# Step-major copies of the recurrent stage: 40 on ScalarE against 12 on GpSimd

**Profile.** How to read it: one execution, slowest core, us unless ns; L and a number is a source line. 1 busy time by engine, 2 the same in 40 slices (tenths; PEclk the granted TensorE clock), 3 DMA queues, 4 the chain that set the end, 5 groups by cost and what they waited for, 6 DMA issues and landing times.

```text
span 1035.9 us, 13392 instructions
## 1 busy us (share of the span) xinstructions
PE 928.0 (90%) x3987; PEld 606.9 (59%) x3987; DVE 615.2 (59%) x2155; ACT 603.3 (58%) x1520; POOL 159.2 (15%) x458
## 2 busy tenths in 40 slices
PE   3799867878888986999999999999999999999994
PEld 2555554455556664666888777885444466654442
DVE  5577766745668784477445797434544444544676
ACT  0456646736537773277644355535966688875556
POOL 0233333313333332000000000000000000000055
PEclk9799977867779896799999999999999999999998
DMA  9100000000000000000000000000000000000014
GB/s 257 49 1 1 0 1 1 1 1 1 1 1 2 1 1 1 1 1 1 1 1 1 1 2 1 1 1 0 1 1 0 1 0 1 1 0 1 0 41 122
DMA packets 14328, 12.99 MB, mean 13 GB/s; under 512 B 896, under 2 KB 11056, under 8 KB 14256
## 3 DMA queue, kind: packets, MB, share of 16 engines
q1 hardware_dynamic: 14018, 11.98, 4.1%
q10 hardware_dynamic: 238, 0.16, 0.1%
HBM read 7.89 MB, written 4.19 MB: 12 GB/s over the span
## 4 chain that ended last, share of the span: by engine, by line
PE 73%; DVE 16%; ACT 6%; issue 3%; DMA 1%; POOL 1%; ACTq 0%; DVEq 0%; POOLq 0%
PE bank L938 17%; PE bank L962 9%; PE bank L857 3%; PE bank L799 3%; PE bank L789 3%; PE bank L813 3%; PE bank L847 3%; PE bank L620 2%; PE bank L619 2%; PE bank L506 2%; PE bank L753 2%; PE bank L764 2%; PE bank L925 1%; PE bank L865 1%; PE bank L917 1%
## 5 line engine op out<-in xcount | busy, mean ns | idle before, releaser
L1409 ACT ACTIVATE hid_t<-bank,gate_b 128x512 f32<-128x512 f32 (+1 forms) x252 | 148.9, 630 | 48.9 <-PE bank L962 48.2
L1518 POOL TENSOR_SCALAR x<-x,perm 128x128 f32<-128x128 f32 x32 | 29.3, 928 | 592.7 <-DVE perm L2169 592.7
L962 PE MATMUL bank<-ms,w_t 128*128 128x512 f32 (+1 forms) x288 | 110.8, 528 | 0.1
L938 PE MATMUL bank<-hid_t,w_t 128*128 128x336 f32 (+1 forms) x296 | 106.6, 506 | 1.2 <-DVE x L2144 1.2
L938 PE MATMUL bank<-feat_t,w_t 128*128 128x512 f32 x208 | 93.1, 603 | 0.0
L938 PEld LDWEIGHTS bank<-hid_t,w_t 128*128 128x128 f32 x296 | 55.8, 190 | 46.2 <-issue 25.8
L962 PEld LDWEIGHTS bank<-ms,w_t 128*128 128x128 f32 x288 | 54.1, 190 | 48.1 <-issue 33.8
L938 PEld LDWEIGHTS bank<-feat_t,w_t 128*128 128x128 f32 x208 | 39.1, 189 | 51.0 <-issue 46.7
L1197 ACT ACTIVATE con<-bank,con 128x1 f32<-128x1 f32 x62 | 16.2, 261 | 89.3 <-PE bank L620 89.2
L1416 ACT ACTIVATE hid_t<-hid_t 128x512 f32<-128x512 f32 (+1 forms) x72 | 41.8, 581 | 34.9 <-DVE hid_t L2128 25.6
L1043 ACT ACTIVATE x<-x,perm 128x128 f32<-128x128 f32 x128 | 52.3, 482 | 2.6 <-DVE perm L1550 2.6
(11 more groups left out here) (420 smaller groups left out, 2121.7 us busy)
## 6 DMA issues: line engine op xcount, KB each, us to landing
out<-x SPq DMA_DIRECT2D x16, 256.0 KB, 3.0
con<-in_constants SPq DMA_DIRECT2D x1, 449.0 KB, 3.1
feat_t<-in_L_gnn_W SPq DMA_DIRECT2D x2, 128.0 KB, 3.6
e_int<-in_L_gnn_src ACTq DMA_DIRECT2D x1, 128.0 KB
l_w<-in_L_gnn_W SPq DMA_DIRECT2D x2, 64.0 KB
wg<-in_L_gnn_Wg SPq DMA_DIRECT2D x2, 64.0 KB
adj_n<-in_adj SPq DMA_DIRECT2D x1, 64.0 KB, 3.3
x<-in_x SPq DMA_DIRECT2D x4, 0.5 KB, 10.3
```

Source lines behind the costliest of these rows:

```text
L938: return mm(bank[4 * u + BANK_OF[g]][:, 0:w], w_t[:, WB_IH + 4 * (it.p - 1) + g, :], lstm_x(n), start=True, stop=(it.k == 0))
L962: mm(bank[4 * u + BANK_OF[g]][:, 0:w], w_t[:, WB_HH + 4 * (it.p - 1) + g, :], lstm_h_of(it.chain)[:, 0:w], start=False, stop=True).then_in ...
L1409: f(dst[:, 0:w], bank[4 * u + BANK_OF[g]][:, 0:w], ACT.Tanh if g == G_G else ACT.Sigmoid, bias=gate_b[:, 4 * (it.p - 1) + g:4 * (it.p - 1) ...
```

**Timings so far.**

| what | value |
|---|---|
| time, median of 3 runs | 1037.89 us (1037.68 to 1038.09) |
| time of the profiled execution | 1037.68 us |
| its span | 1035.9 us |
| TensorE matmul busy (PE) | 928.0 us, 90% |
| VectorE busy (DVE) | 615.2 us, 59% |
| ScalarE busy (ACT) | 603.3 us, 58% |
| GpSimd busy (POOL) | 159.2 us, 15% |
| chain that ended last | PE 73%, DVE 16%, ACT 6% |

**Task.**

```python
def _lstm_last(Wih, Whh, bih, bhh, xs):
    bias = bih + bhh
    def step(carry, x_t):
        h, c = carry
        g = x_t @ Wih.T + h @ Whh.T + bias
        i, f, gg, o = jnp.split(g, 4, axis=-1)
        c = jax.nn.sigmoid(f) * c + jax.nn.sigmoid(i) * jnp.tanh(gg)
        h = jax.nn.sigmoid(o) * jnp.tanh(c)
        return ((h, c), None)
...
for p in range(1, MAX_SKIP + 1):
    nw = Tv // p
    wins = h[:, :nw * p, :].reshape(Bv * nw, p, Hd)
    last = _lstm_last(Wih[p - 1], Whh[p - 1], bih[p - 1], bhh[p - 1], wins)
    idx = jnp.arange(nw) * p + (p - 1)
    h = h.at[:, idx, :].set(last.reshape(Bv, nw, Hd))
```

**Change tried.** ScalarE's 40 copies (24 in pass 3, 16 in pass 4), with the table that placed them, are taken out. GpSimd makes one copy for each group of batches, all steps at once: 8 in pass 3 (1008 elements a partition) and 4 in pass 4 (2048 elements), through four-dimensional access patterns, in order, each behind the last item of the pass before that feeds it. TensorE's wait counts groups and not single steps.

```diff
@@ def lstm_gates(n):
-                        pe.wait_ge(s["lstm_turned"], STEP_MAJOR_DONE[it.p, it.chain])
+                        pe.wait_ge(s["lstm_turned"], (it.p - 3) * B // BATCHES[3] + it.chain + 1)
@@ ScalarE
-            def lstm_step_major(p, g, k):
-                nb, nw = BATCHES[p], P // p
-                act.wait_ge(s["lstm_h"], fed_by(p, g) + 1)
-                f(turned[:, g * nb * P + k * nb * nw:g * nb * P + (k + 1) * nb * nw].rearrange("q (a n) -> q a n", a=nb),
-                  feat_t[:, g * nb:(g + 1) * nb, k:k + (nw - 1) * p + 1:p], ACT.Copy).then_inc(s["lstm_turned"], 1)
-
@@ def lstm():
                     lstm_gate_acts(n)
                     lstm_tanh(n)
-                    for p, g, k in STEP_MAJOR_AT.get(n, ()):
-                        lstm_step_major(p, g, k)
@@ GpSimd
+            for p in range(3, SKIPS + 1):
+                nb, nw = BATCHES[p], P // p
+                for g in range(B // nb):
+                    feeding = [LAST_OF[p - 1, c] for c in range(g * nb // BATCHES[p - 1], (g + 1) * nb // BATCHES[p - 1])]
+                    pool.wait_ge(s["lstm_h"], max(feeding) + 1)
+                    pool.tensor_copy(
+                        turned[:, g * nb * P:g * nb * P + nb * nw * p].rearrange("q (k a n) -> q k a n", k=p, a=nb),
+                        feat_t[:, g * nb:(g + 1) * nb, 0:nw * p].rearrange("q a (n k) -> q k a n", k=p))\
+                        .then_inc(s["lstm_turned"], 1)
             for t in FIN_POOL:
                 pool.wait_ge(s["ln_scale"], FIN_BASE + fin_group(t) + 1)
```

More of the change, by code:

```diff
@@ L143 @@
 N_ITEMS = len(ITEMS)
[L146 to L168, removed]
 def gate_count(n, g):
```

**Effect.** New time over old: 1.0099, so slower.

| | before | after |
|---|---|---|
| time, median of 4 runs | 1037.99 us (1037.68 to 1039.13) | 1048.16 us (1047.91 to 1048.79) |
| span of the profiled execution | 1035.9 us | 1047.3 us |
| PE busy | 928.0 us | 934.7 us |
| ACT busy | 603.3 us | 575.8 us |
| POOL busy | 159.2 us | 187.1 us |

The changed kernel is slower: ratio 1.0099, 95% interval 1.0087 to 1.0111, about 10.2 us (9.0 to 11.5 by the interval). ScalarE did get most of its time back (603.3 to 575.8 us, 27.5 of some 33 us); VectorE, whose work is the same, is busy for 18.3 us more.

The account below looks back on a forecast made before the run. The prediction took TensorE to bound the recurrent stage, so only its 0.40 us lost behind ScalarE's copies and 0.26 us in the next passes could return: 1037.9 - 0.7 = 1037.2 us, range 1036.0 to 1038.8.

Parts of the forecast that it names:

- TensorE sets the pace, and ScalarE's copies cost only 0.7 us of it: Recurrent stage: TensorE is busy 29.84 of 30 us; removing ScalarE's copies returns 0.40 and 0.26 us, about 0.7 us.
- Elsewhere in the stage TensorE's passes follow each other without a gap: Recurrent stage outside the stretch from 866.23 to 876.82 us: matmul passes run without gaps, so nothing more can be returned.
- The copies are ready in time: GpSimd's copies in the recurrent stage: the tightest is fed at about 917 us and read after 960 us, so it fits.
- A copy takes 7.25 ns an element, 7.3 and 14.8 us: GpSimd's new copies: from 928 ns for 128 elements a partition, 1008 elements take 7.3 us and 2048 take 14.8 us.
- GpSimd's work would not slow VectorE: 691 ns beside an idle GpSimd, 696 ns beside a busy one: Argument against a slower result: the same VectorE multiplication took 691 ns beside idle GpSimd, 696 ns where GpSimd worked.
- If it did slow VectorE, each operation would grow by half, in some 15 steps, and the time be near 1045 us: Between matmul groups: strided GpSimd copies slow VectorE, TensorE waits about 0.5 us per step; slower by over 0.2%, chance 0.07.
- Twelve copies in place of forty: Recurrent stage: 40 copies, some 33 us of ScalarE's time, go away; 12 larger ones on GpSimd fit in time.

**Why the prediction was wrong.**

The forecast was 1037.2 us (1036.0 to 1038.8), no measurable change; the changed kernel took 1048.16 us against 1037.99, a ratio of 1.0099 (1.0087 to 1.0111).

**Main cause.** A GpSimd copy within SBUF, the on-chip memory, holds VectorE's next multiplication of two SBUF operands until the copy ends. GpSimd's copy of 2048 elements takes 3.88 us; the multiplication that starts 0.10 us after it takes 4.15 instead of 0.51 us; ScalarE's tanh, the hidden state and TensorE's next matmuls stand behind it, and TensorE waits 2.19 us. This happens at three copies of that size in pass 3; with a wait of 0.3 us behind a smaller one TensorE's waits sum to 6.9 us. The restarts (the matmuls right behind a wait take longer) add 2.8 us, 1.96 of them at the one place where the granted clock fell to half of full speed after the wait. Without any copy (the reordering left out) the kernel took 0.9999 (0.9990 to 1.0009) of the time before, and the stretch from the end of pass 2 to the start of pass 4 shrank from 114.98 to 105.35 us; before the change it was 106.05. That accounts for some 9 of the 10.2 us, within the interval (9.0 to 11.5). With GpSimd doing all the copying in 40 pieces of 336 or 512 elements the ratio was 0.9992 (0.9982 to 1.0001), and the stretch again 105.35 us.

The Trainium skill, page "SBUF — State Buffer", section "Who interferes with whom", states that a VectorE instruction with two inputs in SBUF contends with a GpSimd instruction that reads SBUF, and not with one that only writes it; its section "Summary: rules for kernel authors" adds that the second one to issue "fully blocks" until the first finishes. The traces agree for the copy (4.15 us beside it) and for a memset in its place (0.51 us). They do not for GpSimd's scalings, which read SBUF too: beside them the same kind of multiplication took 0.66 to 0.75 us, against 0.69 elsewhere, and here the measurement decides.

Point by point:

- *TensorE sets the pace, and ScalarE's copies cost only 0.7 us of it.* Right. Without any copy the stretch is 105.35 instead of 106.05 us, 0.70 us less. Taking 27.5 us off ScalarE gave back no more than this.
- *Elsewhere in the stage TensorE's passes follow each other without a gap.* Misread for the end of the stage, without effect on the sum: before the change TensorE waited twice there, 1.2 us together, for VectorE's additions ahead of the final normalisation, behind the last of ScalarE's copies.
- *The copies are ready in time.* Right, and by more than was said. TensorE never waited for a copy, only for the hidden state.
- *A copy takes 7.25 ns an element, 7.3 and 14.8 us.* Wrong by a factor of four to five. The rate was taken from a scaling instruction with two per-partition operands on 128 elements (928 ns). The copies took 1.53 and 1.90 ns an element, 1.55 and 3.88 us. The copy's length is the length of the hold, so at the forecast rate the same hold would have been 14.8 us long and, by the slack measured here, the loss larger; that is an argument and was not run. The short copies kept it at 10 us.
- *GpSimd's work would not slow VectorE: 691 ns beside an idle GpSimd, 696 ns beside a busy one.* This is the step that failed. The sum had no term for it, 0 us; the runs showed 9.63 us, by which the stretch is longer with GpSimd's copies than without them. The two numbers are true, though of the four instructions behind 696 ns only three ran beside GpSimd (0.66 to 0.75 us). But the GpSimd instructions in the second case were scalings of 128 elements, 928 ns each, not copies of 2048 elements in 3.88 us. A comparison beside one kind and size of GpSimd instruction was carried to another.
- *If it did slow VectorE, each operation would grow by half, in some 15 steps, and the time be near 1045 us.* The way to slower was named, with chance 0.07; its form was wrong, and that its size (some 8 us) was near is luck. VectorE isn't slowed in proportion: at most one multiplication for each copy is held (4.15 us), and its neighbours keep 0.51 us. So the length of one copy decides, against the slack of the cell it falls into, which is how long the multiplication may take before TensorE waits. With the copies at unit stride, 1.90 us each, the multiplication took 2.16 us, TensorE waited 0.20 us, and the ratio was 1.0013 (1.0003 to 1.0022). In the changed kernel the wait was 2.19 us behind a hold of 4.15; both leave a slack of 1.96 us. The fourth large copy, at the start of pass 4, falls into a cell of 512 columns, where TensorE has more work in hand; behind its hold of 4.13 us TensorE did not wait, and eight passes took 3.56 instead of 3.43 us.
- *Twelve copies in place of forty.* The prediction weighed only whether they are ready in time; what decides is their length. With GpSimd doing all the copying in 40 pieces nothing was lost. With pass 3's eight copies of 1008 elements on GpSimd and pass 4's on ScalarE the ratio was 0.9992 (0.9982 to 1.0001), and the stretch 0.57 us longer than without copies; the loss of the change lies with the large copies.

**What to carry to other kernels.**

When work moves to GpSimd, look at what VectorE does at that moment, not only at whether GpSimd has time: in this kernel a GpSimd copy out of SBUF held VectorE's next instruction with two SBUF operands to the copy's end, and so every engine that waits for that result. Compare the longest single instruction, not the sum, with the slack of the loop it falls into (here 4.15 against 2.0 us), and cut it until it fits: 40 pieces of 0.65 to 1.2 us on the mean, spaced over the items, cost nothing, 12 copies of 1.5 to 3.9 us cost 10 us. In the profile such a hold looks like work and not like waiting: the held instruction is only longer (4.15 us instead of 0.51), and VectorE's busy time grew by 18.3 us with the same work. Before a row of the profile is used to rule out contention, see that the other engine's instruction in it is of the kind and length of the new one.

**What the runs showed of the hardware.**

- The hold ends with the copy: a multiplication of 336 columns (0.51 us when free) ended 0.36 to 0.37 us past the copy's end, for copies of 3.88 and 1.56 us (strided) and 1.90 us (unit stride); one of 512 columns (0.69 us when free) ended 0.54 to 0.55 us past it.
- The hold is not of multiplications alone, and it works both ways. With the copying cut into 40 pieces, an addition of two SBUF operands took 1.30 instead of 0.51 us and ended 0.37 us past the pieces beside it; and a piece of 512 elements, started 0.04 us after the start of a VectorE multiplication, took 1.43 instead of 1.11 us.
- VectorE's statistics instructions, with one SBUF operand, ran beside the copy at 0.3 us each. Whether the one operand or the operation frees them was not tried apart.
- GpSimd's copy depends on the stride of what it reads. At unit stride 1008 elements took 1028 ns and 2048 took 1896 (1.02 and 0.93 ns each), at a stride of three elements 1545 ns for 1008, and at four 3893 ns for 2048 (1.53 and 1.90 ns each). The Trainium skill, page "GPSIMD Engine Reference", section "Performance pitfalls for Q7 kernels", puts reads with a step over 8 bytes at 50% more time an element, for kernels written for GpSimd's own cores. The trace has 50% more at 12 bytes and 105% more at 16 bytes, and here the measurement decides.
- Not every reading GpSimd instruction holds VectorE so: beside the scalings of the final normalisation (16 in a row, 928 ns each) VectorE's multiplication of two SBUF operands took 0.75, 0.66 and 0.69 us, against 0.69 elsewhere. Why these leave it free was not tried.
- Behind the first wait of 2.19 us TensorE's granted clock was 0.81, 0.50 and 0.83 in three windows of 2 us, and eight passes took 3.71 instead of 2.26 us; behind the two later waits of the same length they took 2.53 us, at full clock. Why one wait brought the lower clock and the others not stays open.
